# Sixteen-head attention stages: normalisation inside the stage, other transfers of the row maxima, loops written out

**Trace summary.** How to read it: one execution, slowest core, us unless ns; L and a number is a source line. 1 busy time by engine, 2 the same in 40 slices (tenths; PEclk the granted TensorE clock), 3 DMA queues, 4 the chain that set the end, 5 groups by cost and what they waited for, 6 DMA issues and landing times. The chain is left out here.

```text
span 6334.9 us, 118561 instructions
## 1 busy us (share of the span) xinstructions
PE 5123.1 (81%) x38207; PEld 2643.1 (42%) x38217; DVE 3519.6 (56%) x5633; ACT 3125.7 (49%) x7068; POOL 2547.7 (40%) x2162
## 2 busy tenths in 40 slices
PE   5999779788885999998799998884226999975995
PEld 2444334233332656563465664353101322232784
DVE  5777432376664656554566664466337988821233
ACT  1666633256563655552365664343012877841542
POOL 3333010222213878761687883105563322116125
PEclk7999989889996999999899999996556999977997
DMA  3344211143320000001000000002102333211123
GB/s 96 101 105 106 57 40 50 43 105 97 94 70 21 6 7 7 8 2 82 19 7 6 6 4 5 2 1 65 34 7 75 90 94 83 74 46 46 54 75 90
DMA packets 317744, 313.51 MB, mean 49 GB/s; under 512 B 85382, under 2 KB 242722, under 8 KB 315298
## 3 DMA queue, kind: packets, MB, share of 16 engines
q1 hardware_dynamic: 300834, 285.80, 16.7%
q0 software_dynamic: 16384, 20.69, 1.2%
HBM read 172.15 MB, written 136.32 MB: 49 GB/s over the span
## 5 line engine op out<-in xcount | busy, mean ns | idle before, releaser
L714 ACT ACTIVATE a_prob<-a_PB 128x512 f32<-128x512 f32 x2304 | 1252.1, 596 | 527.5 <-PE a_PB L590 396.8
L638 PE MATMUL a_PO<-a_prob,a_V 128*32 128x256 f32 (+3 forms) x8192 | 726.9, 428 | 20.1 <-ACT a_cn L687 19.9
L822 DVE TENSOR_REDUCE a_blocks<-a_PA 128x8 f32<-128x1024 f32 x512 | 608.4, 1215 | 137.9 <-PE a_PA L590 137.6
L825 DVE TENSOR_REDUCE a_neg<-a_PA 128x2 f32<-128x1024 f32 x512 | 591.5, 1212 | 52.2 <-PE a_PA L603 52.2
L603 PE MATMUL a_PA<-a_KS,a_QS 48*128 48x512 bf16 (+3 forms) x3072 | 477.1, 350 | 158.5 <-DVE a_blocks L822 44.3
L2409 DVE TENSOR_REDUCE f1a_neg<-f1a_PA 128x2 f32<-128x384 f32 (+1 forms) x512 | 266.6, 521 | 479.2 <-PE f1a_PA L2211 467.0
L2339 POOL TENSOR_TENSOR f1a_prob<-f1a_prob,f1a_inv 128x384 f32<-128x384 f32 (+1 forms) x512 | 394.5, 773 | 318.5 <-DVE f1a_inv L2413 318.4
L620 PE MATMUL a_PB<-a_QS,a_KS 51*128 51x512 bf16 (+3 forms) x3072 | 453.4, 332 | 71.4 <-ACT a_prob L714 42.3
L2303 ACT ACTIVATE f1a_pt<-f1a_PT 128x512 f32<-128x512 f32 (+1 forms) x512 | 278.4, 544 | 361.8 <-PE f1a_PT L2220 358.5
L2296 ACT ACTIVATE f1a_prob<-f1a_PA,f1a_neg 128x192 f32<-128x192 f32 (+1 forms) x1024 | 405.5, 404 | 95.2 <-DVE f1a_neg L2409 95.2
L603 PEld LDWEIGHTS a_PA<-a_KS,a_QS 48*128 48x128 bf16 x3072 | 119.9, 95 | 699.2 <-issue 333.5
(11 more groups left out here) (442 smaller groups left out, 10338.4 us busy)
## 6 DMA issues: line engine op xcount, KB each, us to landing
a_spill<-a_qkp SPq DMA_DIRECT2D x576, 128.0 KB, 2.4
a_QS<-a_spill SPq DMA_DIRECT2D x384, 96.0 KB, 2.6
a_KS<-a_spill SPq DMA_DIRECT2D x384, 96.0 KB, 2.7
a_raw<-a_cn SPq DMA_DIRECT2D x192, 72.0 KB
f_rows<-tokens_in SPq DMA_DIRECT2D x78, 128.0 KB
tokens_out<-f_rows SPq DMA_DIRECT2D x78, 128.0 KB
tokens_in<-f1g_zero SPq DMA_DIRECT2D x9, 1024.0 KB, 13.9
a_heads<-a_raw SPq DMA_DIRECT2D x32, 256.0 KB, 3.3
```

Source lines behind the costliest of these rows:

```text
L638: mm = nc.tensor.matmul(PO[32 * j:32 * j + 32, first:last], V[:, par, t, 8 * e + pr], prob[:, k % st.ring, e, c + first - q0:c + last - q0 ...
L714: nc.scalar.activation(prob[:, k % st.ring, e], PB[:, ring_b.slot(0, ("b", s, e))], ACT.Exp, scale=scale).then_inc(pb_used, 1)
L822: nc.vector.tensor_reduce(to, of, AX, ALU.max).then_inc(pa_used, 1)
L825: nc.vector.tensor_reduce(neg[:, t, pr], PA[:, bank:bank + 2], AX, ALU.max, negate=True).then_inc(pa_used, 1)
```

**Timings so far.**

| what | value |
| --- | --- |
| time, median of 3 | 6350.87 us (6350.7 to 6353.11) |
| profiled execution: its own time, its span | 6336.72 us, 6334.9 us |
| mean granted clock of TensorE | 0.887 |
| busy: PE, DVE, ACT, POOL | 5123.1, 3519.6, 3125.7, 2547.7 us |
| instructions | 118561 |
| first scaling of the normalisation in layers 0, 1 and 3 | at 43.5, 1198.0 and 4738.0 us |
| VectorE's row maxima, 128x1024 | 1.2 us each, 1152 of them |

**Task.**

```python
h = _layernorm(x, axis=-1) * (1 + ca) + sa
x = x + ga * _L0_attn_ref(h, Wq, bq, Wk, bk, Wv, bv, Wo, bo)
...
def _L0_attn_ref(x, Wq, bq, Wk, bk, Wv, bv, Wo, bo):
    Q = x @ Wq + bq
    K = x @ Wk + bk
    V = x @ Wv + bv
    Q, K = _rope_pair(Q, K)
    ...
    scores = jnp.einsum('bhqd,bhkd->bhqk', Q, K)
    causal = jnp.triu(jnp.ones((n, n), dtype=bool), k=1)
    scores = jnp.where(causal, -jnp.inf, scores)
    attn = jax.nn.softmax(scores / jnp.sqrt(jnp.float32(HEAD_DIM)), axis=-1)
    ctx = jnp.einsum('bhqk,bhkd->bhqd', attn, V)
    ctx = ctx.transpose(0, 2, 1, 3).reshape(bsz, n, d)
    return ctx @ Wo + bo
```

**Change tried.** The three `norm_phase` calls ahead of the sixteen-head phases go; their instructions stand in the first part of `heads16_phase`, writing H in place and sharing `prob` and PSUM with it, with the shift added by GpSimd for the first four batches and by ScalarE for the others. The projections of batches 0 and 1 stand between them, and the steps then start at 0 on TensorE and VectorE. Fills of KS and V are placed in that part as well. The loops over steps are written out in this phase and in the local attention of layer 1. The spill goes in 6 transfers for a batch instead of 12, with the rows of one head together; the rows of the maxima go in 2 transfers instead of 6 and are issued ahead of `stack(i, par, 2)`. In the causal stages the "b" pairs and the turned maxima come one slot later.

```diff
-        self.lead = 6 if causal else 10
+        self.lead = 7 if causal else 10
         self.ring = 10 if causal else 8
-        self.m, self.o, self.v, self.r = (1, 3, 14, 13) if causal else (2, 5, 24, 20)
+        self.m, self.o, self.v, self.r = (2, 3, 14, 14) if causal else (2, 5, 24, 21)
...
-        left = sb("left", [P, NT, 16])
-        mp = sb("mp", [P, NT, 3, 16], BF16)
+        left = sb("left", [P, NT, 2, 8])
+        mp = sb("mp", [P, NT, 2, 3, 8], BF16)
...
+        def square(b):
+            return prob[:, b // 2 % 4, b % 2]
+
+        def dev(q):
+            return prob[:, 4, q % 2]
+
+        def rstd(j):
+            return PA[:, 1 + 2 * (j % 2)]
+
+        spill = nc.dram_tensor(name + "spill", [2, 2, H16, DH8, TERMS // DH8, S], BF16, kind="Internal").ap()
...
         parts = sig("parts", 2)
-        spilled = sig("spilled", 12 * 16)
+        spilled = sig("spilled", 6 * 16)
         stacked = [sig(f"stacked{g}", 4 * 16) for g in range(G)]
         m_split = sig("m_split", 1)
-        m_rows = sig("m_rows", 6 * 16)
+        m_rows = sig("m_rows", 2 * 16)
...
-        def steps(eng, step):
-            for i in range(FIRST_STEP, 4):
-                step(i, i % 2)
-            with eng.Fori(2, B // 2 - 1) as pair:
-                step(pair * 2, 0)
-                step(pair * 2 + 1, 1)
-            for i in range(B - 2, LAST_STEP + 1):
+        def steps(eng, step, first=FIRST_STEP):
+            for i in range(first, LAST_STEP + 1):
                 step(i, i % 2)
...
                     for side, to in enumerate((QS, KS)):
-                        sp.dma_start(to[64 * e:64 * e + TERMS, par, 2 * g:2 * g + 2], spill[par, side, :, of]).then_inc(stacked[g].sem, 16)
+                        sp.dma_start(to[64 * e:64 * e + TERMS, par, 2 * g:2 * g + 2], spill[par, side, of].rearrange("h dd r n -> (dd r) h n")).then_inc(stacked[g].sem, 16)
 
             def step(i, par):
-                if has(i):
-                    stack(i, par, 2)
                 if has(i - 1):
                     b, p = i - 1, 1 - par
                     at_least(sp, pb_used, ring_b.upto(i, ("M", 0)))
-                    for r in range(3):
-                        for e in range(2):
-                            row = 64 * e + TERMS + r
-                            sp.dma_start(QS[row:row + 1, p], mt[16 * r + e:16 * r + 16:2]).then_inc(m_rows.sem, 16)
-                if has(i):
+                    for e in range(2):
+                        rows = slice(64 * e + TERMS, 64 * e + TERMS + 3)
+                        sp.dma_start(QS[rows, p], mt[24 * e:24 * e + 24]).then_inc(m_rows.sem, 16)
+                if has(i) and not (isinstance(i, int) and i == 0):
+                    stack(i, par, 2)
                     stack(i, par, 3)
...
-                    spilled.wait(sp, i + 1, 192)
+                    spilled.wait(sp, i + 1, 96)
...
+                    if isinstance(i, int) and i == -1:
+                        stack(0, 0, 2)
+                        stack(0, 0, 3)
                 if has(i + 2):
                     b = i + 2
-                    parts.wait(sp, b, 2)
                     for g in (2, 3):
                         stacked[g].wait(sp, b - 2, 64)
                     for side in range(2):
+                        parts.wait(sp, b, side + 1)
                         for t0, n, part in TERM_RUNS:
-                            for r in range(n):
-                                sp.dma_start(spill[par, side, (t0 + r) * 8:(t0 + r + 1) * 8].rearrange("dd h n -> h dd n"),
-                                             qkp[:, side, part if side == 0 else r]).then_inc(spilled.sem, 16)
+                            terms = qkp[:, side, part].unsqueeze(1).broadcast_to([P, n, S]) if side == 0 else qkp[:, side, 0:n]
+                            sp.dma_start(spill[par, side].rearrange("h dd r n -> (h dd) r n")[:, t0:t0 + n], terms).then_inc(spilled.sem, 16)
...
+            def center(*batches):
+                for b in batches:
+                    at_least(pe, taken, b - 2)
+                    nc.tensor.matmul(PB[:, b % 3], net.center[:], X[:, b], start=True, stop=True).then_inc(centered, 1)
+
+            def average(q):
+                pe.wait_ge(taken, 4 * q + 4)
+                at_least(pe, deviation, q)
+                for j in range(4):
+                    nc.tensor.matmul(PO[32 * j:32 * j + 32], net.mean[:, 0:32], square((4 * q + j) % 8), start=True, stop=True,
+                                     tile_position=(0, 32 * j)).then_inc(variance, 1)
+
+            def broadcast(q):
+                if q == 0:
+                    pe.wait_ge(ones_there, 1)
+                    pe.wait_ge(g_ready, 1)
+                pe.wait_ge(inverse, q + 1)
+                for j in range(4):
+                    at_least(pe, scaled, 4 * q + j - 1)
+                    nc.tensor.matmul(rstd(j), ones[32 * j:32 * j + 1], dev(q)[32 * j:32 * j + 1], start=True, stop=True).then_inc(spread, 1)
+
+            def project(i, par, n):
+                at_least(pe, pa_used, used_a.before(i, ("Q", n)))
+                nc.tensor.matmul(PA[:, 2 * made_a.slot(par, ("Q", n))], wqk[:, n], H[:, i + 2], start=True, stop=True).then_inc(pa_made, 1)
...
+            center(0, 1, 2, 3, 4)
+            pe.wait_ge(loaded, 16 * LOADS)
+            nc.tensor.matmul(PA[:, 3, 0:1], wo[:], net.mean[:, 0:1] if w_sum else bv[:], start=True, stop=True).then_inc(bias_done, 1)
+            average(0)
+            center(5, 6, 7, 8, 9)
+            average(1)
+            broadcast(0)
+            center(10)
+            pe.wait_ge(shifted_pool, 1)
+            project(-2, 0, 0)
+            project(-2, 0, 1)
+            center(11, 12)
+            average(2)
+            if rope:
+                project(-2, 0, 2)
+            center(13)
+            if rope:
+                project(-2, 0, 3)
+            broadcast(1)
+            center(14, 15)
+            average(3)
+            pe.wait_ge(shifted_pool, 2)
+            project(-1, 1, 0)
+            project(-1, 1, 1)
+            broadcast(2)
+            if rope:
+                project(-1, 1, 2)
+                project(-1, 1, 3)
+            broadcast(3)
+            pe.wait_ge(filled, 3)
+            pe.wait_ge(taken, B)
+            pe.wait_ge(deviation, 4)
+            pe.wait_ge(scaled, B)
+            pe.wait_ge(shifted_act, B - 4)
+            pe.wait_ge(shifted_pool, 4)
+            steps(pe, step, 0)
...
+            def square_and_copy(b):
+                act.wait_ge(centered, b + 1)
+                at_least(act, variance, 4 * (b // 4 - 1))
+                nc.scalar.activation(square(b % 8), PB[:, b % 3], ACT.Square)
+                nc.scalar.activation(H[:, b], PB[:, b % 3], ACT.Copy).then_inc(taken, 1)
+
+            def root(q):
+                act.wait_ge(variance, 4 * q + 4)
+                at_least(act, spread, 4 * (q - 1))
+                nc.scalar.activation(dev(q), PO[:], ACT.Sqrt, bias=net.eps[:, 0:1]).then_inc(deviation, 1)
+
+            def add_shift(q):
+                for b in range(4 * q, 4 * q + 4):
+                    act.wait_ge(scaled, b + 1)
+                    nc.scalar.activation(H[:, b], H[:, b], ACT.Identity, bias=shift[:, b:b + 1]).then_inc(shifted_act, 1)
+
+            act.wait_ge(ones_there, 1)
+            nc.scalar.activation(warm[:], ones[:, 0:1], ACT.Sqrt)
+            for b in range(B):
+                square_and_copy(b)
+                if b % 4 == 0 and b:
+                    root(b // 4 - 1)
+            add_shift(1)
+            root(3)
+            add_shift(2)
+            add_shift(3)
+            act.wait_ge(spread, B)
...
+            pool.wait_ge(filled, 3)
+            nc.gpsimd.memset(V[:], 1.0).then_inc(v_filled, 1)
+            pool.wait_ge(v_filled, 1)
+            for b in range(4):
+                pool.wait_ge(scaled, b + 1)
+                nc.gpsimd.tensor_tensor(H[:, b], H[:, b], shift[:, b:b + 1].broadcast_to([P, S]), ALU.add).then_inc(shifted_pool, 1)
...
+            def invert(q):
+                dve.wait_ge(deviation, q + 1)
+                nc.vector.reciprocal(dev(q), dev(q)).then_inc(inverse, 1)
+
+            def scale_by(q):
+                for j in range(4):
+                    b = 4 * q + j
+                    dve.wait_ge(spread, b + 1)
+                    dve.wait_ge(taken, b + 1)
+                    nc.vector.scalar_tensor_tensor(H[:, b], rstd(j), grow[:, b:b + 1], H[:, b], ALU.mult, ALU.mult).then_inc(scaled, 1)
...
+            invert(0)
+            scale_by(0)
+            lay_out(0, -2, 0, 0)
+            lay_out(0, -2, 0, 1)
+            invert(1)
+            if rope:
+                lay_out(0, -2, 0, 2)
+                lay_out(0, -2, 0, 3)
+            scale_by(1)
+            lay_out(1, -1, 1, 0)
+            lay_out(1, -1, 1, 1)
+            invert(2)
+            scale_by(2)
+            if rope:
+                lay_out(1, -1, 1, 2)
+                lay_out(1, -1, 1, 3)
+            invert(3)
```

(64 more changed lines are left out.)

**Effect.** New time over old: 0.9703, so faster.

The changed kernel takes 6161.81 us (median of 4 runs, 6147.7 to 6168.16) against 6350.78 us for the kernel before: a ratio of 0.9703 (95% interval 0.9686 to 0.972), 189 us faster. The profiled execution took 6168.16 us with a span of 6166.0 us; its mean granted clock is 0.899, before 0.887. The instructions fell from 118561 to 105844.

A forecast was written before the change was run, and what follows sets the result against it. The prediction took TensorE to set the pace in the sixteen-head stages, with a ramp ahead of each where no engine is full. Gains of 66 + 45 + 24 + 20 - 4 = 151 us gave 6200 us, range 6140 to 6262.

The forecast's parts named there:

- Loops: Looped steps: 15 turns in three sixteen-head stages at 3 us give 45 us, twelve local attention turns at 2 us give 24.
- Spill layout: Stack rows read as two pieces of 1 KB instead of one of 2 KB: nothing counted, scores being a batch behind.
- Row maxima: Causal stages: TensorE's waits for the six row transfers go, with two issued ahead of the stacks; 20 us gained.
- Ramp: Ahead of each sixteen-head stage: merged phases bring first scores to 83 to 90 us, 22 us for each of three, 66.
- The longer lead: Two stages: one slot more of lead costs about 2 us in each, 4 us lost.
- The feared side: Sixteen-head work: TensorE starved 0.15 us at each of some 1150 slots, 172 us, so 6372 us; slower by over 0.2%: chance 0.04.

**Why the prediction held in its sum and missed in its terms.**

The main cause of the 189 us is the hardware loops. With nothing but the loops written out the kernel took 6221.4 us, a ratio of 0.9828 to the kernel before, about 110 us. The second cause is the new layout of the spilled queries and keys, 58 us on top (0.9736 with both). What remains, about 20 us with intervals that overlap, is about what the ramp gave by itself, 10 to 18 us. The forecast of 6200 us, range 6140 to 6262, holds the measured 6161.81, but that is luck in part: its terms are wrong in five places, and 41 us too little for the loops and 58 for the layout stand against some 20 too much for the row maxima and some 50 for the ramp.

**Loops: 69 us forecast, some 110 measured.** The step that failed priced a turn at its visible pause, "15 times 3 us", and estimated the local attention at 2 us a turn. The pauses themselves add up to nearly that: the trace of the kernel before has four in each sixteen-head stage, not five, of 3.0 to 3.9 us, 41.6 us in all, and four more of 2.0 to 2.6 us in layer 1. What was left out is the clock behind them. In the 7 us behind a pause of layer 0 TensorE is busy all the time at a granted clock of 0.57, and eight products that take 1.06 us at the full clock take 1.94; behind the other three it is 0.67 to 0.76. With the loops out, ten steps of layer 0 went from 391.3 to 369.8 us, 5.4 us for each of four pauses, and the granted clock there from 0.97 to 1.00. In the same kernel the two phases of the local attention fell from 792.2 + 778.0 to 761.4 + 760.7 us between their first and last score products, 48 us for twelve runs of the loop body, 4.0 each instead of the 2 forecast. Putting only the sixteen-head loops back into the changed kernel gave 6230.12 us and a clock of 0.94 to 0.98 again.

The trace points at the code itself as what TensorE waits for in a pause: in each of the twelve a 16 KB transfer on the instruction queue runs, and TensorE goes on 1.6 to 1.8 us after its end; with the loops put back into the changed kernel it is 1.6 to 1.9. The Trainium skill, "Runtime: NRT & Kernel Launch", section "Instruction fetch mechanics", says that a taken branch to a page outside the prefetched ones has to fetch it first; the trace agrees, with such a transfer in all twelve pauses and 331 packets on that queue against 303 without the loops. The Trainium skill, "TensorE: Matmul & The Clock Gate", section "Loop structure matters more than you think", says that "whether your matmuls stay warm is determined by your loop nest", and warns of a wait for a DMA ahead of each product; here the stop stands at a loop's turn, and the trace agrees that it costs the clock, 1.00 ahead of it and 0.57 behind it.

**Spill layout: nothing forecast, 58 us measured.** The new layout puts the rows of one head together in DRAM. The prediction looked at the reads that stack them back into SBUF ("two pieces of 1 KB instead of one of 2 KB") and not at the issue of the spill's writes; that is the step that failed. Those reads did stay harmless: 2.6 to 2.7 us to landing with either layout. But with the loops written out and only the layout added, SyncE issues a spill in 0.449 us instead of 0.603, and one lands in 1.9 instead of 2.4 us. In layer 1, where eight more transfers for each batch fill the queue, the maxima rows (the negated row maxima, which DMA writes as three more rows of QS) stand behind the spills; they now come 2.2 us sooner after the spills begin. TensorE's wait for them fell from 20.1 to 3.9 us in ten steps, and again a clock followed, 0.96 to 1.00: the ten steps went from 378.5 to 349.8 us, of which only 16 us are that wait. The first scores of layer 0 came a little sooner too, at 106.3 instead of 109.1 us. That the layout gives the 58 us is shown by that run; that the cheaper issue is the way, and not the 0.5 us of the landing, is read from the queue, which is busy almost without a gap from the spills to the rows, and is not isolated by a run.

**Row maxima: 20 us forecast, nothing measured.** The reading that TensorE waits for the six transfers was right, and so was the sense of the remedy, but beside the layout it was superfluous: with six transfers behind the stack reads put back, the changed kernel takes 0.9714 of the time before, with twelve spills 0.9708, with both 0.9732 and 6 us more in layer 1, and the intervals overlap. The step that failed took a wait for the cause of its last arrival: the rows were late because of what stood before them in the queue, and the layout had cured that. Whether two row transfers with the old layout would have cured it as well was not run; what is shown is that the layout is enough without them.

**Ramp: 66 us forecast, 10 to 18 by the run that undoes it.** The step that failed is "I add 15 to 20 us for waits". VectorE's work was counted rightly: four reciprocals of 3.35 us, sixteen scalings and eight reads of 0.75 are 31 us. But from the first reciprocal at 37.27 to the last scaling at 98.96 us it takes 61.7 us, so the waits are 31. In the last two groups reciprocal, broadcast and scalings follow each other strictly: TensorE stands 4.17 us for a reciprocal, then its broadcast takes 2.08 us at a granted clock of 0.50, then VectorE scales two at a time as two PSUM banks allow. The first scores came at 100.18 us, not at 83 to 90, and in no trace with the new ramp before 92.6. With the old ramp and all else new they come at 103.42 us, and that kernel takes 0.9731 of the time before, against 0.9703 for the changed kernel and 0.9714 for the one with six row transfers, timed on the same chip. So most of the forecast gain was not there to be had, and about 6 of the 9 us in layer 0 belong to the spill.

**The longer lead: 4 us of loss forecast.** The products for the exponentials and the turned maxima come one slot later in the causal stages. With the old slots put back into the changed kernel, the stretch of layer 1 is 539.2 instead of 551.9 us, a loss of 13 us there, and that of layer 0 is unchanged; the whole shows no difference (0.9707). It is the part of the change that the final kernel would be better without, if anything.

**The feared side did not come.** The prediction's strongest case against the change was that written-out code and the halved pieces of the stack reads starve TensorE a little at every slot, 172 us in all. In layers 0 and 3 the ten steps at a granted clock of 1.00 are the shortest of all, 369 to 370 and 446 us.

Open: why VectorE's chain of layer 1 is slower with the longer lead, what a spill's faster issue consists of (which dimension of its pattern), what the two row transfers are worth without the new layout, and the exact size of the ramp, whose interval overlaps that of the changed kernel.

**What to carry to other kernels.**

Price a pause of TensorE by what follows it too: look at the granted clock of the microseconds behind, since a stop of 3 to 4 us at a loop turn cost 5 to 6 here, and at late transfers the ten steps won 29 us for 16 us less of waiting. A pause that the profile puts down to "issue" may be a wait for code: compare the packets of the instruction queue with and without the loop. When an engine waits for a transfer, read the issuing queue's timeline ahead of it: what delays it may be another transfer whose issue is dear, and then making the late one cheaper is worth nothing once the queue is free. Undo parts in pairs as well as singly, since single undoings that all cost nothing say only that no one of them is needed.

**What the runs showed of the hardware that was not expected.**

The same 128 KB from 128 partitions into DRAM took SyncE 0.603 us to issue when the destination was cut as 16 heads by 8 strided rows of 1 KB, and 0.449 us as 128 equally spaced rows of 1 KB; the landing fell from 2.4 to 1.9 us. A turn of a hardware loop left TensorE idle for 3.0 to 3.9 us in the kernel before, twelve times, although the code of a stage's loop is the same each time, and for 3.2 to 4.3 us with the loops put back into the changed kernel. In layer 1 of the kernel before a second gap of 2.0 to 2.6 us followed a few products later. In each gap a 16 KB transfer on the instruction queue runs, and the gap ends 1.6 to 1.9 us after it (the second gaps of layer 1 1.2 to 1.4 us), and writing the loops out took 28 of 331 such packets away.
